# A graph kernel whose second projection moves tile by tile into the first edge walk

**Profile.** One profiled execution on the slowest core, in us unless ns is written; L12 is line 12 of the kernel. 1 busy time (PEld: TensorE's weight loads), 2 busy tenths in 40 slices (PEclk: granted clock), 3 DMA queues, 4 the chain that ended last, 5 costly groups with the idle time before them and its releaser, 6 DMA issues. The chain is left out here.

```text
span 5254.0 us, 70630 instructions
## 1 busy us (share of the span) xinstructions
PE 2610.3 (50%) x11840; PEld 1922.3 (37%) x11842; DVE 3254.3 (62%) x10955; ACT 757.9 (14%) x2353; POOL 3215.7 (61%) x3253
## 2 busy tenths in 40 slices
PE   4500165556555536355555555300249989999300
PEld 2300144444334324233333333200247777777300
DVE  9999477878655538688888755563443333333354
ACT  1100000000011002000000000000124444444200
POOL 1040677777677762477777777545347777777722
PEclk8855577777777767677777777755559999999655
DMA  2000243333344421244444344411212222222134
GB/s 89 31 3 0 56 98 96 98 97 97 84 109 109 109 42 40 63 107 105 104 104 100 100 109 109 86 60 40 64 30 36 36 36 36 36 36 38 24 108 143
DMA packets 310443, 376.77 MB, mean 72 GB/s; under 512 B 189223, under 2 KB 221864, under 8 KB 310340
## 3 DMA queue, kind: packets, MB, share of 16 engines
q0 software_dynamic: 137568, 297.93, 24.3%
q1 hardware_dynamic: 151168, 44.90, 3.8%
q10 hardware_dynamic: 21604, 32.98, 1.7%
HBM read 319.08 MB, written 56.63 MB: 72 GB/s over the span
## 5 line engine op out<-in xcount | busy, mean ns | idle before, releaser
L539 POOL DMA_INDIRECT ring<-table,idx x2736 | 2692.0, 984 | 930.4 <-issue 817.7
L829 PE MATMUL bank<-prod,ident 128*128 128x260 f32 x3712 | 1311.9, 516 | 1144.4 <-DVE prod L1305 1140.3
L829 PEld LDWEIGHTS bank<-prod,ident 128*128 128x128 f32 x3712 | 910.9, 257 | 1487.8 <-issue 1315.3
L1282 DVE TENSOR_TENSOR zbuf<-ring,er 128x16 f32<-128x16 f32 x684 | 121.9, 178 | 1162.0 <-DMA ring<-table,idx 856.0
L1305 DVE TENSOR_TENSOR prod<-ring,bank 128x1040 f32<-128x1040 f32 x464 | 571.9, 1233 | 2.9 <-issue 0.2
L931 PE MATMUL bank<-region 128*128 128x256 f32 x1600 | 434.4, 419 | 79.8 <-ACT region L715 79.8
L632 ACT ACTIVATE bank<-escore 128x20 f32<-128x20 f32 x464 | 88.5, 191 | 2445.6 <-DVE escore L1295 2430.6
L922 PE MATMUL bank<-big,region 128*128 (+1 forms) x3200 | 375.8, 279 | 4.7 <-DVE row_f L1435 4.7
L931 PEld LDWEIGHTS bank<-region 128*128 128x128 f32 x1600 | 313.2, 206 | 174.5 <-ACT region L715 98.0
L922 PEld LDWEIGHTS bank<-big,region 128*128 128x128 f32 x3200 | 366.4, 194 | 21.9 <-issue 21.9
L855 PE MATMUL bank<-ident,ring 128*128 128x128 f32 x200 | 49.6, 387 | 543.6 <-DVE ring L1416 449.1
(11 more groups left out here) (295 smaller groups left out, 3639.3 us busy)
## 6 DMA issues: line engine op xcount, KB each, us to landing
ring<-table,idx POOLq DMA_INDIRECT x2736
expert_outputs<-region ACTq DMA_DIRECT2D x100, 256.0 KB
region<-expert_outputs SPq DMA_DIRECT2D x50, 512.0 KB, 4.2
idx<-gnn_slots SPq DMA_DIRECT2D x472, 2.0 KB
table<-row ACTq DMA_DIRECT2D x50, 132.0 KB
big<-in_x SPq DMA_DIRECT2D x5, 1280.0 KB, 11.0
region<-in_L_ffn_W SPq DMA_DIRECT2D x2, 2048.0 KB, 12.2
place<-gnn_steps SPq DMA_DIRECT2D x240, 0.0 KB
```

The costliest lines, as they stand in the source:

```text
L539: pool.indirect_dma_start(tile, None, tab, bass.IndirectOffsetOnAxis(ap=index.bitcast(U32), axis=0)).then_inc(sem, 16)
L829: m = pe.matmul(bank[s % 2][:, 0:w], ident[:, :], prod[s % 2][:, r, :], start=(r == 0), stop=(r == ROUNDS - 1))
L1282: m = mine.put(V.tensor_tensor(zbuf[:, :, :], rg[s][:, :, w:w + 4], er[:, hc].unsqueeze(1).to_broadcast([P, ROUNDS, HEADS]), ALU.add))
```

**Old kernel.**

| | before |
|---|---|
| median of 3 runs | 5260.38 us (5254.2 to 5267.47) |
| the profiled execution | 5255.79 us, span 5254.0 us |
| busy share of the span | PE 50%, PEld 37%, DVE 62%, ACT 14%, POOL 61% |
| gathers of the three walks (ring<-table,idx) | x2736: 16 in each body |
| loads of source indices for the two GNN walks (idx<-gnn_slots) | x472: 4 in each body of either walk, and 4 ahead of each walk |

**Task.**

```python
def _gat_layer(h, W, al, ar, b, src, dst, n_nodes, n_heads, d, residual):
    feat = (h @ W).reshape(n_nodes, n_heads, d)
    el = jnp.einsum('nhd,hd->nh', feat, al)
    er = jnp.einsum('nhd,hd->nh', feat, ar)
    e = el[src] + er[dst]
    e = jnp.where(e > 0, e, NEG_SLOPE * e)
    emax = jax.ops.segment_max(e, dst, num_segments=n_nodes)
    ex = jnp.exp(e - emax[dst])
    denom = jax.ops.segment_sum(ex, dst, num_segments=n_nodes)
    alpha = ex / jnp.where(denom[dst] > 0, denom[dst], 1.0)
    msg = alpha[:, :, None] * feat[src]
    rst = jax.ops.segment_sum(msg, dst, num_segments=n_nodes)
    if residual:
        rst = rst + h.reshape(n_nodes, n_heads, d)
    rst = rst + b.reshape(1, n_heads, d)
    rst = jax.nn.elu(rst)
    return rst.reshape(n_nodes, n_heads * d)
...
h = _gat_layer(inputs, W1, al1, ar1, b1, src, dst, N, H0, HID, residual=False)
h = _gat_layer(h, W2, al2, ar2, b2, src, dst, N, H1, HID, residual=True)
...
x = x + gnn(layernorm(x), src, dst, ...)          # 6250 nodes of 256 floats, 106250 edges, 4 heads of 64
x = x + ffn(layernorm(x), edge_index)             # a third GAT (4 heads of 4) gates 2 of 4 experts 256-512-256
```

**Patch.** The loop of proj2 is gone. Nodes are now ranked lowest degree first, and a table of steps tells for each body which tile, if any, is "due" in it: at most one tile in a body, and the last one body before the end of the walk. At the end of each body of the first walk DVE finishes the tile that is due, or a spare tile of padding if none is (`slot`), ACT and PE turn and multiply it, and POOL scatters its row tile two bodies of gathers later, between the first and second step; so each body has a seventeenth indirect transfer. The number of bodies is now the whole number of fours needed for the steps, rounded up, plus one, where it was rounded down, plus one; this holds for all three walks. The histogram's 128 groups lie beside 40 bodies, with 16 groups to each 20 steps. DVE's step listing has some 20 more small instructions, and ranks sums its parts chunk by chunk.

```diff
-        HIST_BODIES = GROUPS["ffn"] // STEPS
-        TURN = 4
-        assert HIST_BODIES % TURN == 0
+        TURN = 5
+        hist_steps = [b * STEPS + s for b in range(TURN) for s in range(STEPS) if s or b == TURN - 1]
+        HIST_TURNS = GROUPS["ffn"] // len(hist_steps)
+        HIST_BODIES = HIST_TURNS * TURN
+        assert HIST_TURNS * len(hist_steps) == GROUPS["ffn"] and len(hist_steps) % 2 == 0
...
             def walk(L):
                 c = layers[L]
                 g = c["g"]
                 done, n = bodies(pool, L)
-                with pool.Fori(0, n) as k:
+
+                def gathers(k, written=None):
                     for s in range(STEPS):
+                        if s == 1 and written is not None:
+                            slot_write(written + 1)
                         if s % 2 == 0:
                             hold(pool, S(f"walk_idx_in{s // 2}"), (done + k) * 32 + 32 * (phase_of[L] + 1))
                         hold(pool, S(f"walk_rows_free{s}"), done + k + (phase_of[L] + 1))
                         for r in range(ROUNDS):
                             gather(c["ring"][s][:, r, :], table[L], idx[s // 2][:, (s % 2) * ROUNDS + r:(s % 2) * ROUNDS + r + 1],
                                    S(f"walk_rows_in{s}"))
+
+                def slot_write(k):
+
+                    hold(pool, S("slot_index"), k)
+                    scatter(table["gnn2"], gi[0][:, :], row[0][:, :], S("slot_out"))
+                if L == "gnn1":
+                    for k in range(2):
+                        gathers(k)
...
-            tiles_loop("proj2", None, table["gnn2"], row)
...
-            walk("gnn1")
-            projection("proj2", exponentials)
+
+            def next_tile(k):
+
+                probabilities(k, 0)
+                probabilities(k, 1)
+                hold(act, S("slot_neg"), k + 1)
+                act.activation(slot_neg, slot_neg, ACT.Exp).then_inc(S("slot_exp"), 1)
+                probabilities(k, 2)
+                hold(act, S("slot_turned"), k + 1)
+                act.activation(slot_xT, turned_ps.rearrange("p (k n) -> p k n", k=2), ACT.Copy).then_inc(S("slot_turned_in"), 1)
+                probabilities(k, 3)
+                hold(act, S("slot_next"), k + 1)
+                hold(act, S("slot_out"), k * 16 + 16)
+                w = width(64)
+                act.activation(row[0][:, 0:w].rearrange("p (h d) -> p h d", h=HEADS)[:, :, 0:64], next_ps[:, 0:DIM].rearrange("p (h d) -> p h d", h=HEADS), ACT.Copy)
+                act.activation(row[0][:, w:w + 4], next_ps[:, DIM:DIM + 4], ACT.Copy)
+                act.activation(slot_er, next_ps[:, DIM + 4:DIM + 8], ACT.Copy).then_inc(S("slot_row"), 1)
+
+            act.sem_inc(S("slot_row"), 1)
+            _, n = bodies(act, "gnn1")
+            with act.Fori(0, n) as k:
+                next_tile(k)
...
+                def slot_turn(k):
+
+                    pe.wait_ge(S("slot_xn"), k + 1)
+                    for h in range(2):
+                        m = pe.transpose(turned_ps[:, h * P:(h + 1) * P], slot_x[:, h * P:(h + 1) * P], ident[:, :])
+                    m.then_inc(S("slot_turned"), 1)
+
+                def slot_product(k):
+
+                    pe.wait_ge(S("slot_turned_in"), k + 1)
+                    pe.wait_ge(S("slot_row"), k + 1)
+                    for h in range(2):
+                        m = pe.matmul(next_ps, slot_xT[:, h, :], wpair[:, 1, h, :], start=(h == 0), stop=(h == 1))
+                    m.then_inc(S("slot_next"), 1)
                 if L == "gnn1":
 
                     hist_edge(True)
-                    with pe.Fori(0, HIST_BODIES) as k:
-                        for s in range(STEPS):
-                            step(k, s)
-                            hist_group("ffn", k * 2 + s // 2, s % 2)
+                    with pe.Fori(0, HIST_TURNS) as k:
+                        for t in range(TURN * STEPS):
+                            b, s = k * TURN + t // STEPS, t % STEPS
+                            step(b, s)
+                            if s == 1:
+                                slot_turn(b)
+                            if s == 2:
+                                slot_product(b)
+                            if t in hist_steps:
+                                group = hist_steps.index(t)
+                                hist_group("ffn", k * (len(hist_steps) // 2) + group // 2, group % 2)
                     hist_edge(False).then_inc(S("list_hist_done"), 1)
                     starts("ffn")
                     ranks("ffn")
                     with pe.Fori(0, n - HIST_BODIES) as k:
                         for s in range(STEPS):
                             step(k + HIST_BODIES, s)
+                            if s == 1:
+                                slot_turn(k + HIST_BODIES)
+                            if s == 2:
+                                slot_product(k + HIST_BODIES)
...
-            project("proj2", lambda h: wpair[:, 1, h, :], DIM + 8)
...
-                line(V.tensor_scalar(class_b, class_b, -1.0, float(CLASSES - 1), ALU.mult, ALU.add))
...
-                line(V.tensor_copy(total_i, tb[:, TILES:TILES + 1]))
-                line(V.tensor_scalar(more_i, total_i, 2, None, ALU.logical_shift_right))
-                line(V.tensor_scalar(counts[g][:, 0:1], more_i, 1.0, float(least_bodies[g]), ALU.add, ALU.max))
+                line(V.tensor_scalar(due_i, tb[:, 1:TILES + 1], float(STEPS - 1), None, ALU.add))
+                line(V.tensor_scalar(due_i, due_i, 2, None, ALU.logical_shift_right))
+                now, then = due_now
+                line(V.tensor_tensor(now, due_i, iota_f[:, 0:TILES], ALU.subtract))
+                for j in range(6):
+                    d = 1 << j
+                    line.put(V.tensor_copy(then[:, 0:d], now[:, 0:d]))
+                    line(V.tensor_tensor(then[:, d:TILES], now[:, d:TILES], now[:, 0:TILES - d], ALU.max))
+                    now, then = then, now
+                line(V.tensor_tensor(due, now, iota_f[:, 0:TILES], ALU.add))
+                line(V.tensor_scalar(counts[g][:, 0:1], due[:, TILES - 1:TILES], 1.0, float(least_bodies[g]), ALU.add, ALU.max))
+                line(V.tensor_scalar(counts[g][:, 3:4], counts[g][:, 0:1], -1.0, None, ALU.add))
...
+                    mine(V.tensor_copy(body_i, step_no))
+                    mine(V.tensor_scalar(body_i, body_i, 2, None, ALU.logical_shift_right))
+                    mine(V.tensor_copy(body_f, body_i))
+                    mine(V.tensor_tensor(is_due, due.unsqueeze(1).to_broadcast([P, 4, TILES]), body_f.unsqueeze(2).to_broadcast([P, 4, TILES]), ALU.is_equal))
+                    mine(V.tensor_tensor(is_due, is_due, tile_less.unsqueeze(1).to_broadcast([P, 4, TILES]), ALU.mult))
+                    mine(V.tensor_reduce(project, is_due, X, ALU.add))
                     hold(dve, S(g + "_step_out_free"), k + 1)
-                    mine(V.tensor_copy(step_out[:, :, 0], looked[:, :, 0]))
-                    V.tensor_tensor(step_out[:, :, 1], unit_f, within, ALU.add).then_inc(S(g + "_steps_ready"), 1)
+                    mine(V.tensor_scalar(step_out[:, :, 2], project, float(TILES), None, ALU.add))
...
+                    def slot(t):
+
+                        k, s = place_of(t)
+                        q = finished[t // STEPS]
+                        if s == 0:
+                            sv = sums[:, bass.ds(q * w, w)].rearrange("p (h d) -> p h d", h=HEADS)
+                            mine(V.scalar_tensor_tensor(rstd[0][:, :].unsqueeze(2), sv[:, :, 64:65], 0.0, sv[:, :, 64:65], ALU.is_le, ALU.add))
+                            mine(V.reciprocal(rstd[0][:, :], rstd[0][:, :]))
+                            mine(V.tensor_tensor(slot_x.rearrange("p (h d) -> p h d", h=HEADS), sv[:, :, 0:64], rstd[0][:, :].unsqueeze(2).to_broadcast([P, HEADS, 64]), ALU.mult))
+                            mine(V.tensor_tensor(slot_x, slot_x, vecs[:, 2, :], ALU.add))
+                            V.tensor_scalar(slot_neg, slot_x, 0.0, None, ALU.min).then_inc(S("slot_neg"), 1)
+                        if s == 1:
+                            dve.wait_ge(S("slot_exp"), k + 1)
+                            V.scalar_tensor_tensor(slot_x, slot_neg, -1.0, slot_x, ALU.add, ALU.max).then_inc(S("slot_xn"), 1)
+                        if s == 2:
+                            hold(dve, S("slot_out"), k * 16 + 16)
+                            mine.put(V.tensor_copy(gi[0][:, :], home[:, bass.ds(q, 1)]))
+                            dve.wait_ge(S("slot_xn"), k + 1)
+                            mine(V.tensor_copy(big2[:, bass.ds(q * DIM, DIM)], slot_x))
+                        if s == 3:
+                            dve.wait_ge(S("slot_row"), k + 2)
+                            mine(V.tensor_copy(er[:, bass.ds(q * HEADS, HEADS)], slot_er))
+                            dve.sem_inc(S("slot_index"), 1)
...
                         if beside is not None and t:
```

(116 more changed lines are left out.)

64 lines of the change are left out of this document (34 added, 30 removed).

**Outcome.** The kernel needs nearly the same time, 0.37% more.

| | before | after |
|---|---|---|
| median | 5259.26 us (7 runs) | 5278.51 us (7 runs) |
| ratio to before, 95% interval | | 1.0037 [1.0024, 1.0049] |
| span of the profiled execution | 5254.0 us | 5281.6 us |
| gathers of the three walks | x2736 | x2784 |

The account below looks back on a forecast made before the run. The prediction took the first walk to be bound by POOL. Its terms, -166 + 74 + 45 + 15 = -32 us, or -17 with all three extra bodies, led to 5238 us, range 5195 to 5290.

Parts of the forecast that it names:

- The gain: Between last ordering scatter and second walk's first gather: proj2 and its memset go, some 37 of 203.6 us stay; gain 166.
- The cost of the slots: First walk: a scatter in each body at POOL's pitch of 1.25 us, 59 times, adds 74 us.
- the 24.5 that the prediction named as the way to be wrong: Histogram bodies: DVE cannot hide slot work; 40 bodies at 24.5 us, not about 23, end at 5300; slower by over 0.3%: 0.24.
- The histogram's slowdown keeps its size: First walk: the histogram's cost of about 75 us over the bare pitch stays, its groups being the same 128.
- The extra bodies: Rounding up costs one 20 us body in each walk unless steps divide by four: likeliest 60 us, on average 45.
- Stalls of 15 us in all: Last slot's tail, longer listings before the walk, and DVE's third-step waits for the previous scatter: 15 us.

**Why the prediction was wrong.**

The forecast was 5238 us, 21 us faster than the 5259 us before; the range, 5195 to 5290, held the 5278.51 us measured, but the direction was wrong: the kernel is slower by 0.37%. That the range held it was luck: the forecast's sum had DVE's new work hidden.

**The main cause.** The forecast had no term for DVE's new work in each body (the "slot" that finishes a tile), and that work cost some 50 us. In the profiled executions the stage that held proj2 became 166.6 us shorter, but the first walk grew by 146.3, from 1280.2 to 1426.5 us. With five of DVE's new vector instructions left out of each body the walk took 1376.4 us, 50.1 less, and the whole kernel 43 us less. With the row scatter left out as well the walk took 1299.1 us, another 77.3 less, which is the walk of before and one body of 20 us. So the growth is a body, the scatters at about the 74 us of the forecast, and 50 us of DVE's work; by its own sum the forecast expected to gain only 17 to 32 us.

**The second cause.** The number of bodies is rounded up, which the change needs only for the last tile of the first walk, and this added a body of pure padding to each of the other two walks, 49 us in the profiled executions. With these two bodies left out, and nothing else changed, the ratio to before falls from 1.0037 to 0.9939, 51 us: the change would have been a gain of 0.6%. The forecast had most of this term.

**The gain: right.** From the last ordering scatter to the second walk's first gather everything but node loading, step listing and index loading was to go, 166 us. That gap fell from 203.6 to 37.5 us, by 166.1. The listing grew by 5.0 us where 4 were allowed.

**The cost of the slots: the step that failed.** The forecast priced the new work of a body by POOL alone, 59 scatters at 1.25 us, 74 us, and took DVE to stay behind POOL because DVE's busy time would rise only from 17.8 to about 19 us in a body of 22 to 23. The busy time came out as said (745.5 us in 40 bodies, 18.6 each), but busy time isn't the length of DVE's chain. In 600 us of the histogram stretch DVE was idle before the first instruction of a step for 99.4 us before the change and for 109.2 after, not much more. But before, 59.5 of these ended with the landing of gathered rows: DVE was waiting for POOL's work. After, none did: 104.3 us stand where the code reads registers and turns the loop, with nothing waited for, and 4.9 behind DVE's own copy. POOL's wait for DVE went from 4.0 to 42.6 us. So the 40 histogram bodies took 24.0 us each where POOL's work by the forecast's terms is 23.1 (20.0 for the gathers, 1.25 for the scatter, 75 us over 40 bodies for the histogram), near the 24.5 that the prediction named as the way to be wrong, to which it gave the smaller chance.

Two things in DVE's chain are only partly priced. The changed kernel reads a third register in each body; at the turn of the one-body loop the idle time is 2.89 us where it was 2.27 with two, but no run took that read alone away. And the end of a turn of the histogram loop, where DVE drains, adds 3.2 us: with ten bodies in a turn instead of five, four such ends went and the kernel took 12 us less. The body at such an end took 2.3 us more than its neighbours before the change too, so only part of the 3.2 is new.

The price of the scatter shows which chain counts. Left out of the changed kernel it saved some 5 us, which the noise does not tell from nothing; left out when DVE had been relieved of five instructions it saved 74 us, 1.25 x 59. The forecast's 74 us was the true cost of the transfer on POOL, and it was not the whole cost of the slots: two chains lie side by side at 21 to 24 us a body, and only the longer counts. The forecast needed both lengths.

**"The histogram's slowdown keeps its size": wrong.** The forecast kept the histogram's cost at 75 us because its 128 groups stay the same. They do, but they are now work on the engine that sets the pace. Placed beside 32 bodies again, with the slots kept, they make the kernel 25 us slower (ratio 1.0084), so where they lie does matter.

**The extra bodies: right mechanism, too small.** One body of 20 us in each walk, 60 us if the steps don't divide by four, was thought likeliest, and 45 us entered the sum. All three came. The third walk grew by 20.2 us, the second by 28.8, because ahead of its last body POOL waits 7.3 us for row numbers; with the first walk's body at 21.7 us they make 71 us.

**Stalls of 15 us in all: too small.** The last slots alone keep the ordering waiting 6.8 us longer (22.7 us from the last gather of the first walk, 15.9 before). The body beside which DVE sums the expert graph's ranks takes 7.9 us more, 1.25 of them its scatter.

**What to carry to other kernels.**

Before new work goes beside a loop, measure each engine's chain through one body, waits for its own results and register reads included, and compare it with the pace: an engine at 77% busy can be the one that everything waits for, and here its share had been 79% when it was not. The sign to look for is who waits for whom. Before the change POOL, which fills the ring, already waited 4.0 us in 600 for DVE, which empties it, so in some bodies DVE had no slack left. And check what a schedule adds elsewhere: a count rounded up for one loop, and shared by three, cost here more than the whole net loss (51 us against 19).

**What the runs showed of the hardware.**

**Gathers stretch beside DVE instructions with two inputs in SBUF.** DVE builds the histogram's one-hots by comparing two bf16 arrays that both lie in SBUF, 1.23 us each. Before the change, between 700 and 1300 us, the 171 gathers that overlap such an instruction take 1.33 us on average and up to 2.00; the 255 that overlap no one-hot take 0.95, none over 0.96. One pair in the changed kernel's timeline:

```profile
1537.93 1.23 DVE L1063 TENSOR_TENSOR region<-iota_b,region 128x1024 bf16<-128x1024 bf16 x1
1538.00 1.97 POOL L549 DMA_INDIRECT ring<-table,idx  x1 [0.30 <-issue]
1539.07 0.57 DVE L1065 TENSOR_TENSOR region<-iota_b,region 128x400 bf16<-128x400 bf16 x1
```

It is not DVE's being busy that does it: of those 255 gathers 142 overlap the equally long fp32 product of rows and weights, whose weights lie in PSUM, and none of them takes over 0.96. Nor is it bf16 alone: in the changed kernel gathers beside the slot's fp32 sum of two SBUF operands take 1.04 us on average and up to 1.17. No run varied the place of an operand by itself.

The page "SBUF — State Buffer" of the Trainium skill, in "Who interferes with whom", says that a DVE instruction with two SBUF inputs contends with a GpSimd instruction that reads SBUF. The gathers, which take their row numbers from SBUF, agree. The same section says that in its probe a tensor_tensor did not stall a DMA issued from GpSimd; for these indirect ones the trace shows otherwise, 1.33 us against 0.95.

**Gathers of the padding row keep the DMA engines busier for fewer bytes.** Engine sums around the end of the second walk in the changed kernel (the last two columns are the DMA engines' share and GB/s). The last body's gathers start at 3353.05, and every one of them takes the padding row 128 times. The share has risen already beside the body ahead of it, to 0.61 between 3320 and 3340; the trace does not tell which of that body's rows are padding.

```profile
3300.00:3320.00 20.00, 12.27 (x32) 8.78 (x32) 11.49 (x41) 0.76 (x4) 15.12 (x17) 0.76 0.41 109
...
3340.00:3360.00 20.00, 10.96 (x25) 7.72 (x26) 9.31 (x31) 0.57 (x3) 9.92 (x11) 0.59 0.75 80
3360.00:3375.00 15.00, 5.92 (x16) 3.96 (x14) 4.65 (x19) 0.38 (x2) 9.69 (x11) 0.63 0.89 82
```

The DMA engines are busy for up to 0.89 of the time at 82 GB/s, where ordinary bodies need 0.41 for 109. Before the change the end of that walk shows it too: a share of 0.78 at 64 GB/s between 3360 and 3375 us. That the equal addresses are the reason is the reading that fits; no run varied the addresses alone.
